# One queue and one place for the load of a layer's weights, in a kernel of two attention blocks on 8 cores

## The chip, the cores and the metric

The kernel runs on 8 NeuronCores of one Trainium2 chip, each with its own part of the data. Each core has five instruction streams: TensorE (PE, matmul), VectorE (DVE), ScalarE (ACT), GpSimd (POOL) and SyncE (SP, here only for issuing transfers). Sixteen DMA engines per core move data between HBM and SBUF, and within SBUF. The metric is the device time of the slowest core in microseconds. Three runs of the kernel before took 94.34, 94.84 and 95.09 us, so the median is 94.84 us.

## The reference, cut to what matters

The input is x of shape (4, 512, 128). Two branches read its layer norm, and their results are added to x.

```python
x = L0_attn_x
xn = _layernorm(x)
x = x + attn(xn, Wqkv, Wout, head_scales, head_dirs) + ffn(xn, wqkv, ..., wo, ln_g, ln_b, w1, b1, w2, b2)

# attn, "main": 8 heads of 16, causal over 512 tokens
scores = einsum('bhqd,bhkd->bhqk', q, k) * scale + head_scales * q_proj * k_proj
out = softmax(where(causal, scores, -inf)) @ v @ Wout

# ffn, "window": 2 layers, each
q, k, v = split(shift_token(x) @ wqkv)          # 8 heads of 64
q, k = rotary_xpos(l2norm(q) * qs, l2norm(k) * ksc)
x = x + local_attention(q, k, v) @ wo           # windows of 64, one window back
h = layernorm(shift_token(x)) * lg + lb
a, g = split(h @ w1 + b1)
x = x + (a * gelu(g)) @ w2 + b2
```

The weights `wo`, `w1` and `w2` of one layer are what the text calls a layer's weights.

## The kernel before

Each core computes 320 rows of one batch entry (with the tokens ahead of them that attention needs). Nothing passes between cores. The windowed branch works on token tiles of 128: layer 0 has tiles n = 0, 1, 2 and layer 1 has n = 3, 4, 5. For each tile the steps are `qkv n w` (projection), `rope`, `add`, `sums`, `log`, `newton`, `norm` (norm and rotation of q and k), `ropeT` (transposes), `mask` and `score`, `max`, `exp`, `weights`, `wT`, `pv`; then per layer and chunk of rows `wo`, `centre`, `var`, `rstd`, `mlp`, `w2`. The main branch (`mqkv`, `split`, `mmax`, `mmaxT`, `mexp`, `mpv`, `mden`, `out0`) is woven between them. It works on stacks: q and k are each split into three bf16 parts (`part`), and twelve small SBUF-to-SBUF transfers, six into `stq` and six into `stk`, lay these parts under one another. The first matmul that reads the stacks is `mmax 0 0`; it waits until all twelve have landed.

The order is written out by hand in one list, `ORDER`. Each engine walks through this list and carries out its own part of each step, so an engine's instructions stand in the order of the list, and semaphores keep the data right. A number behind `@` is the PSUM bank, a letter behind `/` the engine. Steps called `load k` are loads from HBM; all of them are issued by SyncE. SyncE also issues the stacks' transfers (`stacks`, in the steps `mqkv` and `split`, L862) and copies of values between partitions (`ve`, in the steps `v`, L894 and L899). Each of those waits on SyncE for what it copies, and everything behind it in SyncE's order waits with it.

`load 13` brings the weights of layer 0, `lay[:, 0, :]` (L845, 789 KB, rows of 1578 fp32 numbers). In the list it stands behind `v 2` (SyncE waits there for the values of the third tile) and behind `load 18` (rows of x), and ahead of `load 15` (`cf`, constants) and later `load 16` (`Wf` of layer 1). The first reader is `wo 0 0` on TensorE, which waits for `oT` (the output of attention of the first two tiles, copied by VectorE in `pv`) and for `s_lay[0]`. `load 14` brings the weights of layer 1 later in the program.

On ScalarE, `log 0` is a logarithm and an exponential (L989, L991) that give the first tile's reciprocal norms; VectorE's `newton 0` reads them. Behind it in ScalarE's order come `v 0` (copy of the values to `va`), the copy of the first part of the keys (`mqkv 1`), the second part of the queries (`split 0`, L974), and the squares of `qkv 1 0`. GpSimd takes the second part of the queries for `split 0` (L935) and then works on `add` (L662) and `norm` (L671).

Of the kernel before, what the change touches and what calls it, by code (L numbers as in the profile page):

```python
# [20 lines left out]
U16 = mybir.dt.uint16  # L21
# [6 lines left out]
B, T, D = 4, 512, 128  # L28
# [10 lines left out]
KPAD = MD * len(TERMS)  # L39
KMAX = KPAD + 2  # L40
KM = KMAX + 3
# [3 lines left out]
INNER = FH * FD  # L45
# [8 lines left out]
OWN = 320  # L54
# [6 lines left out]
CHUNKS = [(0, 2, 96, 1), (192, 1, 128, 2)]  # L61
NCK = len(CHUNKS)
# [142 lines left out]
ORDER = """  # L205
stats 0, load 0, stats 1, load 1, load 2, xn 0, xT 0@0, qkv 0 0@1, load 5, load 3, load 9, xn 1, load 4, load 6,
neg 0, tables 0 0/D, norm 0 0, xcopy 0, load 8, rope 0 0, xT 1@2, add 0 0/D, load 11, xcopy 1/A, qkv 0 1@3, geo,
load 12, sums 0, tables 0 2/D, mqkv 0@4, log 0, qkv 0 2@5, v 0, newton 0, tables 0 1/D, rope 0 1, mqkv 1@6, split 0,
qkv 1 0@0, rope 1 0, rope 1 1, add 0 1, qkv 1 1@1, sums 1, ropeT 0 0@2, qkv 1 2@4, mqkv 2@5, qkv 2 0@3, norm 0 1,
mask 0 0@6, add 1 1/D, add 1 0, mask 0 1@2, ropeT 0 1@0, log 1, split 1, newton 1, max 0 0, mask 1 0@5, qkv 2 1@1,  # L210
v 1, score 0, mask 1 1@0, exp 0 0, max 0 1, norm 1 0, qkv 2 2@4, norm 1 1, add 2 1, rope 2 1, ropeT 1 0@6,
ropeT 1 1@1, norm 2 0, norm 2 1, rope 2 0, log 2, sums 2, exp 0 1, add 2 0/D, mask 2 0@3, score 1, newton 2,
max 1 0, mask 2 1@6, max 1 1, weights 0 0, v 2, mmax 0 0@1, load 18, mmax 0 1@2, ropeT 2 0/D@4, weights 1 0,
exp 1 0, ropeT 2 1/D@1, load 13, mmax 0 2@5, tables 1 0, load 15, weights 1 1/D, mmax 0 3@2, exp 1 1, wT 0 0@4,
max 2 0, score 2, tables 1 1, max 2 1, wT 1 0@1, neg 1, wT 1 1@0, mmax 0 4@5, pv 0 0/D@4, pv 1 0/D@2, exp 2 0,
weights 2 0, mmax 0 5@1, mmax 0 6@0, weights 2 1, mmax 1 0@5, wo 0 0@4, exp 2 1, wT 2 0@3, mmax 1 1@2, load 16,
mmax 1 2@1, centre 0 0/D@6, wT 2 1@0, tables 1 2, mmax 1 3@5, var 0 0@4, mmax 1 4@3, pv 2 0@2, rstd 0 0@1,
# [17 lines left out]
def parse(text):  # L235
    steps, engine, bank = [], {}, {}
    for words in text.replace("\n", " ").split(","):
# [7 lines left out]
        if b:  # L245
# [10 lines left out]
FILLS = ("xT", "mqkv", "qkv", "ropeT", "mask", "wT", "pv", "wo", "centre", "var", "rstd", "mlp", "w2", "outx",  # L256
         "mmax", "mmaxT", "mexp", "mden")
BANKS = 7


FIRST_ZEROS = 15
# [62 lines left out]
def build(nc, x_first, x_rest, x_rows, Wqkv, wqkv, in_first, in_after, rope, layers, tail, consts, masks, stack_rows, out):  # L324
# [15 lines left out]
    for st in steps:  # L340
        kind, key, n = {"add": "sum", "norm": "qk", "weights": "wn"}.get(st[0], st[0]), st[1:], 1
# [4 lines left out]
        elif kind == "ropeT":  # L346
            kind, key = ("kT" if st[2] or packed(st[1]) else "qT"), st[1:2]
        elif kind == "mqkv":
            kind, key = ("part0", st[1:]) if st[1] < 2 else ("mv", ())
        elif kind == "centre":  # L350
            kind = "cen"
# [4 lines left out]
    with ExitStack() as ctx:  # L356
# [9 lines left out]
        cf = sb("cf", [P, N_F32, P])  # L366
        cb = sb("cb", [P, N_BF16, P], BF16)
        xi = sb("xi", [P, 2, D])
        identf, identb = xi[:, 1, :], cb[:, IDENTB, :]
        zero = sb("zero", [P, 1, P], BF16)  # L370
        Wm = sb("Wm", [P, 3 * D])

        tl = sb("tl", [P, 3, D])
        WoE, b2row = tl[:, 0:2, :], tl[:, 2, :]
        first = sb("first", [P, N_FIRST])
        after = sb("after", [P, N_NEXT])
# [8 lines left out]
        Wf = sb("Wf", [P, DEPTH, 3 * INNER])  # L385

        lay = sb("lay", [P, DEPTH, N_LAYER])
# [4 lines left out]
        rp = sb("rp", [P, NTW - 1, 2, 2, HALF])  # L392
# [6 lines left out]
        xtok = sb("xtok", [P, NT - 1, D])  # L399
        xres = sb("xres", [P, N_SLICES, D])  # L400
# [13 lines left out]
        stq = sb("stq", [P, MH, OWN], BF16)  # L414
        stk = sb("stk", [P, MH, T], BF16)
# [39 lines left out]
        s_consts = sem("consts_in")  # L455
        s_main = sem("main_in")
        s_masks = sem("masks_in")
        s_neg = sem("qk_scales_turned")
        s_first = sem("first_in")
        s_after = sem("next_in")  # L460
        s_rope_rest = sem("rope_rest_in")
        s_wf = [sem(f"win_qkv_in{w}") for w in range(3)]
        s_lay = [sem(f"layer_weights_in{l}") for l in range(DEPTH)]
        s_wf1 = sem("win_qkv_in_next")
# [138 lines left out]
        def rows_of(a, j):  # L603

            first, k, wd, _ = CHUNKS[j]
            return a[first:first + k * wd].rearrange("(t p) d -> p t d", p=wd)
# [6 lines left out]
        def slots(j):  # L613
            ks = [k for k, _ in slices_of(j)]
            return slice(ks[0], ks[-1] + 1)
# [191 lines left out]
        def rows_plus_bias(eng):  # L807
# [3 lines left out]
            for j in range(NCK):  # L811
                at = xres[0:CHUNKS[j][2], slots(j), :]
                eng.tensor_tensor(at, at, b2row[0:CHUNKS[j][2], :].rearrange("p (a d) -> p a d", a=1)
                                  .to_broadcast([CHUNKS[j][2], CHUNKS[j][1], D]), ALU.add).then_inc(s_rows, 1)

        block = ctx.enter_context(nc.Block())

        @block.sync
        def _(sp):
            def load(sp, k):  # L820

                if k == 0:
                    sp.dma_start(xi[:, :, :], x_first).then_inc(s_x[0], 16)
                elif k == 1:
                    sp.dma_start(xtok[:, :, :], x_rest).then_inc(s_x[1], 16)
                elif k < 5:
                    w = k - 2
                    sp.dma_start(Wf[:, 0, INNER * w:INNER * (w + 1)], wqkv[0, :, INNER * w:INNER * (w + 1)])\
                        .then_inc(s_wf[w], 16)
                elif k == 5:  # L830
                    sp.dma_start(first[:, :], in_first).then_inc(s_first, 16)
                elif k == 6:
                    sp.dma_start(rp[:, :, :, :, :], rope).then_inc(s_rope_rest, 16)
                elif k == 8:
                    sp.dma_start(after[:, :], in_after).then_inc(s_after, 16)
                elif k == 9:
                    sp.dma_start(Wm[:, :], Wqkv).then_inc(s_main, 16)
                elif k == 11:
                    sp.dma_start(cb[:, :, :].bitcast(U16), masks).then_inc(s_masks, 16)
                elif k == 12:  # L840
                    sp.dma_start(stk[KPAD:KM, :, :].bitcast(U16), stack_rows[0:KM - KPAD]).then_inc(s_rows_in, 16)
                    sp.dma_start(stq[KPAD:KMAX, :, :].bitcast(U16), stack_rows[KM - KPAD:, :, 0:OWN]).then_inc(s_rows_in, 16)
                elif k < 15:
                    l = k - 13
                    sp.dma_start(lay[:, l, :], layers[l]).then_inc(s_lay[l], 16)  # L845
                elif k == 15:
                    sp.dma_start(cf[:, :, :], consts).then_inc(s_consts, 16)
                elif k == 16:
                    sp.dma_start(Wf[:, 1, :], wqkv[1]).then_inc(s_wf1, 16)
                elif k == 17:  # L850
                    sp.dma_start(tl[:, :, :], tail).then_inc(s_tail, 16)
                else:
                    assert k == 18
                    for j in range(NCK):
                        sp.dma_start(xres[0:CHUNKS[j][2], slots(j), :], rows_of(x_rows, j)).then_inc(s_xr, 16)  # L855

            def stacks(w, p, sem_, n):

                sp.wait_ge(sem_, n)
                for r_, term in enumerate(TERMS):  # L860
                    if term[w] == p:
                        sp.dma_start((stq, stk)[w][MD * r_:MD * (r_ + 1), :, :], part[:, w, p, cols(w)])\  # L862
                            .then_inc(s_stk, 16)

            for st in steps:
                kind = st[0]

                if kind == "mqkv" and st[1] < 2:
                    stacks(st[1], 0, *ready("part0", st[1]))
                elif kind == "split":  # L870
                    w = st[1]
                    stacks(w, 1, s_p1, w + 1)
                    stacks(w, 2, s_p2, w + 1)
                elif kind == "load":
                    load(sp, st[1])
                elif kind == "mmaxT":

                    sp.wait_ge(s_mmT, 1)
                    for i in range(2):
                        sp.dma_start(stq[KMAX:KM, :, P * i:P * i + P], mmT[N_MAX * i:N_MAX * (i + 1), :])\  # L880
                            .then_inc(s_mst, 16)
                    for a in range(2):
                        sp.dma_start(stq[KMAX:KM, a:MH:2, 2 * P:OWN],
                                     mmT[2 * N_MAX:3 * N_MAX:2, WIN * a:WIN * a + WIN]).then_inc(s_mst, 16)
                elif kind == "v":

                    n = st[1]
                    l, t = tile_of(n)
                    i = t - TILE0
                    sp.wait_ge(*ready("v", n))  # L890
                    if i:
                        if l:
                            sp.wait_ge(done["pv"], valued(n - NTW))
                        sp.dma_start(ve[0:WIN, i, :, :], va[0:WIN, i, :, :]).then_inc(s_ve[i], 16)  # L894
                    if i + 1 < NTW:
                        if l:
                            sp.wait_ge(done["pv"], valued(n - NTW + 1))
                        if not packed(n):
                            sp.dma_start(ve[WIN:P, i + 1, :, :], va[WIN:P, i, :, :]).then_inc(s_ve[i + 1], 16)  # L899
                        else:  # L900
                            for a in range(2):
                                sp.dma_start(ve[WIN:P, 1, FH // 2 * a:FH // 2 * (a + 1), :], vp[WIN * a:WIN * a + WIN, :, :])\
                                    .then_inc(s_ve[1], 16)
                elif kind == "out":
                    j = st[1]
                    sp.wait_ge(s_yo, j + 1)
                    sp.dma_start(rows_of(out, j), yo[0:CHUNKS[j][2], slots(j), :]).then_inc(s_out, 16)
            sp.wait_ge(s_out, 16 * NCK)
# [48 lines left out]
        def _(act):  # L957
# [10 lines left out]
            table(EXP_LOG)  # L968
            for st in steps:
                kind = st[0]  # L970
                if kind == "split":
                    w = st[1]
                    act.wait_ge(s_re, w + 1)
                    act.activation(part[:, w, 1, cols(w)], rest[:, w, cols(w)], ACT.Copy).then_inc(s_p1, 1)  # L974
# [700 lines left out]
```

## Time and profile before

| | before |
|---|---|
| median of 3 runs | 94.84 us (94.34 to 95.09) |
| the profiled execution | 94.93 us |
| its span on the slowest core (core 1) | 93.1 us |
| spans of the 8 cores | 91.3 to 93.1 us |
| granted TensorE clock | 1.000 on every core |
| PE busy | 86.6 us (93%) |
| DVE busy | 75.6 us (81%) |
| ACT busy | 56.7 us (61%) |
| POOL busy | 33.7 us (36%) |
| DMA packets of the data queue | 5424, 7.58 MB, 34.4% of 16 engines |

How to read it: the span runs from the first to the last instruction of a core; the time of the run adds about 1.8 us around it. PE includes dummy matmuls on a tile of zeros (`acc<-zero`), so that a busy PE is not always useful work. In the rows, a time is in us from the start of the span. "x4" is a count of instructions. The brackets at the end of a row hold the idle time of the engine just before it and what ended it. The wait for a DMA that is named in a bracket was ended by the landing of that transfer.

### The profile page before, as it was taken

How to read it: one execution, taken by the hardware profiler on the slowest of the kernel's cores; microseconds unless marked ns; L12 is line 12 of the kernel's file. 1: busy time of each engine (PE TensorE's matmuls, PEld its weight loads, DVE VectorE, ACT ScalarE, POOL GpSimd, SP SyncE). 2: the span in 40 equal slices, each digit the busy share in tenths (PEclk: the TensorE clock that was granted, in tenths of full speed). 3: DMA queues.
4: the chain of work that ended last, by engine and by line, in shares of the span. 5: the costliest groups of instructions: out<-in, count | busy, mean ns of one | idle time of the engine just before them, and what ended most of it. 6: DMA issues, size and time to landing. Idle time of an engine off the chain costs nothing.

```text
span 93.1 us, 2542 instructions; the slowest of 8 cores (91.3 to 93.1 us)
## 1 busy us (share of the span) xinstructions
PE 86.6 (93%) x871; PEld 60.4 (65%) x871; DVE 75.6 (81%) x187; ACT 56.7 (61%) x176; POOL 33.7 (36%) x44
## 2 busy tenths in 40 slices
PE   5979999999999995999997999999999999999990
PEld 2326354543555883877976865667679677999980
DVE  0268999999989999496578799999999999944751
ACT  5004458478489496156521898999999892508520
POOL 4221007948949435702020228185642400032000
PEclk9999999999999999999999999999999999999999
DMA  1889605993654689400000002860004200000002
GB/s 48 97 242 314 227 6 144 173 115 70 144 86 112 87 198 314 163 0 7 0 0 0 3 11 67 189 260 0 11 0 83 71 0 0 0 7 0 0 0 70
DMA packets 5436, 7.73 MB, mean 83 GB/s; under 512 B 731, under 2 KB 4203, under 8 KB 5419
## 3 DMA queue, kind: packets, MB, share of 16 engines
q1 hardware_dynamic: 5424, 7.58, 34.4%
q8 instruction: 7, 0.11, 0.6%
q14 instruction: 5, 0.04, 0.2%
HBM read 5.07 MB, written 0.16 MB: 56 GB/s over the span
## 4 chain that ended last, share of the span: by engine, by line
PE 60%; DMA 13%; DVE 11%; ACT 5%; issue 4%; POOL 2%; SPq 2%; DVEq 0%; POOLq 0%; ACTq 0%
PE ps L1305 47%; DMA lay<-in_layers 9%; PE acc L1305 5%; DVE turns L1181 5%; DMA xtok<-in_x_rest 4%; PE ps L1425 3%; PE ps L1379 3%; DVE ss L1149 3%; POOL turns L671 2%; ACT L965 1%; SPq L855 1%; ACT sq L1014 1%; PE ps L1326 1%; ACT gl L1045 1%; ACT pw L1030 1%
## 5 line engine op out<-in xcount | busy, mean ns | idle before, releaser
L1305 PE MATMUL ps<-Wf,xs 128*64 128x128 f32 (+1 forms) x60 | 16.5, 432 | 0.6 <-DVE xs L1263 0.6
L671 POOL TENSOR_TENSOR turns<-turns,rn 128x512 f32<-128x512 f32 (+1 forms) x10 | 10.5, 1061 | 14.6 <-DVE rn L1167 14.4
L1030 ACT ACTIVATE pw<-ps,wmx 128x128 f32<-128x128 f32 (+1 forms) x40 | 13.9, 378 | 0.5 <-DVE wmx L1207 0.4
L1305 PE MATMUL acc<-zero 128*128 128x512 bf16 x36 | 11.3, 441 | 1.0 <-DVE zero L1064 1.0
L1181 DVE TENSOR_TENSOR turns<-ps,rt 128x1024 f32<-128x1024 f32 (+1 forms) x10 | 11.3, 1162 | 0.0
L1305 PE MATMUL ps<-cb 128*128 128x128 bf16 (+5 forms) x72 | 11.1, 258 | 0.0
L1014 ACT ACTIVATE sq<-ps 128x512 f32<-128x512 f32 (+1 forms) x11 | 6.2, 574 | 5.1 <-PE ps L1305 5.1
L662 POOL TENSOR_TENSOR turns<-turns 128x512 f32<-128x512 f32 x6 | 7.6, 1273 | 4.6 <-DVE turns L1181 4.6
L949 POOL TENSOR_TENSOR rl<-vl,mhalf 128x2 f32<-128x2 f32 (+1 forms) x4 | 2.5, 629 | 18.1 <-DVE vl L1233 18.1
L1305 PEld LDWEIGHTS ps<-Wf,xs 128*64 128x64 f32 (+1 forms) x60 | 6.4, 161 | 4.1 <-issue 3.5
L1030 ACT ACTIVATION_READ_ACCUMULATOR pw<-ps,wmx 128x1 f32 x40 | 8.9, 223 | 0.0
L1274 DVE TENSOR_REDUCE mmx<-ps 128x1 f32<-128x448 f32 (+2 forms) x14 | 8.7, 638 | 0.0
L632 ACT ACTIVATE pT<-ps 128x512 f32<-128x512 f32 x8 | 4.6, 605 | 5.9 <-PE ps L1425 5.7
L1305 PE MATMUL ps<-hc,lay 128*128 128x192 f32 (+3 forms) x48 | 7.7, 305 | 0.0
L1305 PEld LDWEIGHTS acc<-zero 128*128 128x128 bf16 x36 | 3.7, 111 | 6.0 <-issue 3.8
L1053 ACT ACTIVATE pm<-ps 128x512 f32<-128x512 f32 (+1 forms) x16 | 7.5, 570 | 0.0
L1252 DVE SCALAR_TENSOR_TENSOR gl<-ps,first,gl 128x192 f32<-128x192 f32 (+3 forms) x12 | 4.6, 382 | 2.9 <-ACT gl L1045 2.5
L1305 PEld LDWEIGHTS ps<-cb 128*128 128x128 bf16 (+2 forms) x72 | 5.4, 101 | 2.3 <-issue 2.0
L1149 DVE TENSOR_REDUCE ss<-sq 128x8 f32<-128x512 f32 (+1 forms) x11 | 6.7, 650 | 0.0
L740 POOL TENSOR_TENSOR pw<-pw,wrec 128x512 f32<-128x512 f32 (+1 forms) x6 | 5.8, 968 | 2.6 <-DVE wrec L1214 2.6
L1379 PE MATMUL ps<-xi,turns 128*128 128x128 f32 x42 | 6.5, 279 | 0.2 <-POOL turns L671 0.2
L1207 DVE TENSOR_REDUCE wmx<-ps 128x4 f32<-128x512 f32 (+2 forms) x12 | 6.4, 571 | 0.3 <-PE ps L1305 0.2
(132 smaller groups left out, 187.8 us busy)
## 6 DMA issues: line engine op xcount, KB each, us to landing
lay<-in_layers SPq DMA_DIRECT2D x2, 789.0 KB, 6.3
ve<-va SPq DMA_DIRECT2D x7, 128.0 KB, 2.4
Wf<-in_wqkv SPq DMA_DIRECT2D x3, 256.0 KB, 6.0
stk<-part SPq DMA_DIRECT2D x6, 128.0 KB, 3.9
Wf<-in_wqkv SPq DMA_DIRECT2D x1, 768.0 KB, 10.1
stq<-part SPq DMA_DIRECT2D x6, 80.0 KB, 3.2
after<-in_after SPq DMA_DIRECT2D x1, 224.0 KB, 7.4
cb<-in_masks SPq DMA_DIRECT2D x1, 224.0 KB, 7.1
```

The lines of the kernel that those rows point to most:

```text
L662: eng.tensor_tensor(cos, cos, sin[:, :, ::-1, :], ALU.add)\
L671: eng.tensor_tensor(qk[:, b, hs, :], qk[:, b, hs, :], rn[:, b, hs].rearrange("p (h a) -> p h a", a=1).to_broadcast([P, hs.stop - hs.start, ...
L740: eng.tensor_tensor(at, at, wrec[:, b, blocks(a)].rearrange("p (c a) -> p c a", a=1).to_broadcast([P, NP, k]), ALU.mult).then_inc(made_by( ...
L1014: act.activation(sq[:, n % 2, hs, :], bank(st)[:, 0:FD * (hs.stop - hs.start)] .rearrange("p (h d) -> p h d", d=FD), ACT.Square)\
L1030: act.activation(at, src[:, keys_of(n) * c:keys_of(n) * (c + 1)], ACT.Exp, bias=wmx[:, b, k:k + 1], accum_out=wsum[:, b, k:k + 1]).then_in ...
L1053: act.activation(pm[:, k, 0:exp_width(k)], bank(st)[:, 0:exp_width(k)], ACT.Exp).then_inc(s_pm, 1)
L1149: dve.tensor_reduce(ss[:, b, hs], sq[:, b, hs, :], AX.X, ALU.add).then_inc(s_ss, 1)
L1181: dve.tensor_tensor(turns[:, b, :, hs, :], raw.rearrange("p (k h d) -> p k h d", k=1, d=FD).to_broadcast([P, 2, many, FD]), rope_table(n, ...
L1207: dve.tensor_reduce(wmx[:, b, k:k + e], src, AX.X, ALU.max, negate=True).then_inc(s_wmx, 1)
L1274: dve.tensor_reduce(mmx[:, to:to + n], src, AX.X, ALU.max, negate=True).then_inc(s_mmx, 1)
L1305: return pe.matmul(o, a, b, start=start, stop=stop)
L1379: i = pe.transpose(o[:, P * c:P * c + P], qk[:, n % 2, h:h + 2, :].rearrange("p h d -> p (h d)"), identf)
```

## The change

The load of layer 0's weights (`load 13`) is issued by ScalarE in place of SyncE. Its place in the list moves from behind `ropeT 2 1` to behind `log 0`. To let two engines share the code, the function `load` is taken out of SyncE's block and gets the engine as an argument; it is otherwise the same, and line numbers behind it move by a few lines. `load 14` and all others stay on SyncE.

```diff
-load 12, sums 0, tables 0 2/D, mqkv 0@4, log 0, qkv 0 2@5, v 0, newton 0, tables 0 1/D, rope 0 1, mqkv 1@6, split 0,
+load 12, sums 0, tables 0 2/D, mqkv 0@4, log 0, load 13, qkv 0 2@5, v 0, newton 0, tables 0 1/D, rope 0 1, mqkv 1@6, split 0,
...
-exp 1 0, ropeT 2 1/D@1, load 13, mmax 0 2@5, tables 1 0, load 15, weights 1 1/D, mmax 0 3@2, exp 1 1, wT 0 0@4,
+exp 1 0, ropeT 2 1/D@1, mmax 0 2@5, tables 1 0, load 15, weights 1 1/D, mmax 0 3@2, exp 1 1, wT 0 0@4,
...
+ACT_LOADS = (13,)
...
         @block.sync
-                elif kind == "load":
+                elif kind == "load" and st[1] not in ACT_LOADS:
                     load(sp, st[1])
...
         @block.scalar
             for st in steps:
                 kind = st[0]
-                if kind == "split":
+                if kind == "load" and st[1] in ACT_LOADS:
+                    load(act, st[1])
+                elif kind == "split":
```

The order of SyncE's instructions around the old place, before the change. `ve<-va` are copies of values, `xres` the rows of x, `Wf` (128x1536) the projection of layer 1.

```order
L862 DMA stk<-part 16x8x512 x3
L894 DMA ve<-va 64x512
L899 DMA ve<-va 64x512
L894 DMA ve<-va 64x512
L855 DMA xres<-in_x_rows 96x2x128
L855 DMA xres<-in_x_rows 128x128
L845 DMA lay<-in_layers 128x1578
L847 DMA cf<-in_consts 128x256
L849 DMA Wf<-in_wqkv 128x1536
L880 DMA stq<-mmT 3x8x128 x2
```

The same place after the change:

```order
L864 DMA stk<-part 16x8x512 x3
L896 DMA ve<-va 64x512
L901 DMA ve<-va 64x512
L896 DMA ve<-va 64x512
L853 DMA xres<-in_x_rows 96x2x128
L853 DMA xres<-in_x_rows 128x128
L845 DMA cf<-in_consts 128x256
L847 DMA Wf<-in_wqkv 128x1536
L882 DMA stq<-mmT 3x8x128 x2
```

The row of `lay` is gone, and `cf` and `Wf` have moved up by one.

ScalarE's order around the new place, before the change. `part<-ps` are the first parts of the main branch, `part<-rest` the second, `rln` and `rn` the step `log 0`.

```order
L632 ACTIVATE part<-ps 128x320
L989 ACTIVATE rln<-ssc 128x12
L991 ACTIVATE rn<-rln 128x12
L632 ACTIVATE va<-ps 128x512
L632 ACTIVATE part<-ps 128x512
L974 ACTIVATE part<-rest 128x320
L1014 ACTIVATE sq<-ps 128x512 x2
```

And after the change:

```order
L634 ACTIVATE part<-ps 128x320
L993 ACTIVATE rln<-ssc 128x12
L995 ACTIVATE rn<-rln 128x12
L843 DMA lay<-in_layers 128x1578
L634 ACTIVATE va<-ps 128x512
L634 ACTIVATE part<-ps 128x512
L978 ACTIVATE part<-rest 128x320
L1018 ACTIVATE sq<-ps 128x512 x2
```

The DMA issue stands between the exponential of `log 0` and the copy of the first values. No other instruction has moved on ScalarE.

## Rows read from the trace of the kernel before

**Rows 1.** Timeline, PE of core 1: start us, us, what, [idle before <-releaser]

```profile
27.25 0.36 PE L1305 MATMUL ps<-stk,stq 98*128 98x448 bf16 x1
...
37.23 1.54 PE L1305 MATMUL ps<-oT,lay 128*128 128x192 f32 x8 [1.05 <-DMA lay<-in_layers]
```

**Rows 2.** Chain of work that ended last, core 1: start us, us, what

```profile
29.18 7.92 DMA lay<-in_layers
```

**Rows 3.** Timeline, PE of cores 2, 4 and 7, with each core's span

```profile
core 2 of [0, 1, 2, 3, 4, 5, 6, 7], span 92.4 us
27.77 0.35 PE L1305 MATMUL ps<-stk,stq 98*128 98x448 bf16 x1 [0.21 <-issue]
...
36.59 1.05 PE L1305 MATMUL ps<-oT,lay 128*128 128x192 f32 x5 [0.15 <-DMA lay<-in_layers]
core 4 of [0, 1, 2, 3, 4, 5, 6, 7], span 92.2 us
27.26 0.35 PE L1305 MATMUL ps<-stk,stq 98*128 98x448 bf16 x1 [0.34 <-issue]
...
36.43 1.21 PE L1305 MATMUL ps<-oT,lay 128*128 128x192 f32 x6 [0.65 <-DMA lay<-in_layers]
core 7 of [0, 1, 2, 3, 4, 5, 6, 7], span 92.4 us
...
36.46 1.21 PE L1305 MATMUL ps<-oT,lay 128*128 128x192 f32 x6 [0.45 <-DMA lay<-in_layers]
```

**Rows 4.** Timeline, SP: three rows of core 1, then core 2, then core 4

```profile
21.80 1.41 SPq L862 DMA_DIRECT2D stk<-part  x1
23.26 0.58 SPq L862 DMA_DIRECT2D stk<-part  x1
29.18 0.43 SPq L845 DMA_DIRECT2D lay<-in_layers  x1
...
22.04 1.80 SPq L862 DMA_DIRECT2D stk<-part  x1
...
21.40 1.94 SPq L862 DMA_DIRECT2D stk<-part  x1
```

**Rows 5.** DMA issues, us to landing: last `stk`; `lay` at 29.18; `lay` at 58.15

```profile
stk<-part SPq DMA_DIRECT2D x1, 128.0 KB, 3.8
...
lay<-in_layers SPq DMA_DIRECT2D x1, 789.0 KB, 7.9
...
lay<-in_layers SPq DMA_DIRECT2D x1, 789.0 KB, 4.8
```

**Rows 6.** Stretches, core 1: engines' busy us; last three: clock, DMA share, GB/s

```profile
14.00:17.00 3.00, 3.00 (x12) 1.51 (x12) 2.93 (x7) 2.36 (x6) 2.47 (x3) 1.00 0.63 156
17.00:21.00 4.00, 4.00 (x33) 1.97 (x35) 3.93 (x8) 2.56 (x6) 2.55 (x3) 1.00 1.03 135
21.00:24.00 3.00, 2.99 (x27) 1.25 (x17) 2.85 (x6) 1.86 (x7) 2.73 (x3) 1.00 0.28 62
...
59.30:62.30 3.00, 3.00 (x40) 2.18 (x39) 2.90 (x8) 2.95 (x9) 1.39 (x2) 1.00 0.84 272
```

**Rows 7.** DMA queues, core 1, 21.15 to 21.25 us: packets, MB, share

```profile
q8 instruction: 1, 0.02, 102.1%
```

**Rows 8.** Timeline, core 1, around ScalarE's new issue: ACT, then POOL, then PE

```profile
13.50 0.58 ACT L632 ACTIVATE va<-ps 128x512 f32<-128x512 f32 x1
...
14.52 0.46 ACT L974 ACTIVATE part<-rest 128x320 bf16<-128x320 f32 x1
...
17.77 0.60 ACT L632 ACTIVATE mv<-ps 128x512 f32<-128x512 f32 x1 [1.16 <-PE ps L1305]
...
15.22 0.79 POOL L935 TENSOR_TENSOR part<-rest,part 128x320 bf16<-128x320 f32 x1
...
17.41 1.04 POOL L671 TENSOR_TENSOR turns<-turns,rn 128x512 f32<-128x512 f32 x1
...
18.70 0.66 PE L1379 MATMUL ps<-xi,turns 128*128 128x128 f32 x4
```

**Rows 9.** Timeline, DVE of core 1

```profile
38.81 0.74 DVE L1225 TENSOR_TENSOR xa<-ps,xs 64x192 f32<-64x192 f32 x2 [1.11 <-PE ps L1305]
```

More of the change, by code:

```diff
@@ L814, in rows_plus_bias, with load @@
                                   .to_broadcast([CHUNKS[j][2], CHUNKS[j][1], D]), ALU.add).then_inc(s_rows, 1)
+        def load(eng, k):
+            if k == 0:
+                eng.dma_start(xi[:, :, :], x_first).then_inc(s_x[0], 16)
+            elif k == 1:
+                eng.dma_start(xtok[:, :, :], x_rest).then_inc(s_x[1], 16)
+            elif k < 5:
+                w = k - 2
+                eng.dma_start(Wf[:, 0, INNER * w:INNER * (w + 1)], wqkv[0, :, INNER * w:INNER * (w + 1)])\
+                    .then_inc(s_wf[w], 16)
+            elif k == 5:
+                eng.dma_start(first[:, :], in_first).then_inc(s_first, 16)
+            elif k == 6:
+                eng.dma_start(rp[:, :, :, :, :], rope).then_inc(s_rope_rest, 16)
+            elif k == 8:
+                eng.dma_start(after[:, :], in_after).then_inc(s_after, 16)
+            elif k == 9:
+                eng.dma_start(Wm[:, :], Wqkv).then_inc(s_main, 16)
+            elif k == 11:
+                eng.dma_start(cb[:, :, :].bitcast(U16), masks).then_inc(s_masks, 16)
+            elif k == 12:
+                eng.dma_start(stk[KPAD:KM, :, :].bitcast(U16), stack_rows[0:KM - KPAD]).then_inc(s_rows_in, 16)
+                eng.dma_start(stq[KPAD:KMAX, :, :].bitcast(U16), stack_rows[KM - KPAD:, :, 0:OWN]).then_inc(s_rows_in, 16)
+            elif k < 15:
+                l = k - 13
+                eng.dma_start(lay[:, l, :], layers[l]).then_inc(s_lay[l], 16)
+            elif k == 15:
+                eng.dma_start(cf[:, :, :], consts).then_inc(s_consts, 16)
+            elif k == 16:
+                eng.dma_start(Wf[:, 1, :], wqkv[1]).then_inc(s_wf1, 16)
+            elif k == 17:
+                eng.dma_start(tl[:, :, :], tail).then_inc(s_tail, 16)
+            else:
+                assert k == 18
+                for j in range(NCK):
+                    eng.dma_start(xres[0:CHUNKS[j][2], slots(j), :], rows_of(x_rows, j)).then_inc(s_xr, 16)
         block = ctx.enter_context(nc.Block())
@@ L819, in _ @@
         def _(sp):
[L820 to L855, printed above, removed]
             def stacks(w, p, sem_, n):
```

## The prediction, made before the changed kernel was run

> **What bounds the kernel now.** I began with the profile's page: TensorE is busy 93% of the span, VectorE 81%, ScalarE 61%, and the one transfer with a large share of the chain that ended last is the load of a layer's weights (`lay`). Then the timeline of TensorE on the slowest core, core 1: from 27 to 48 us its instructions follow one another, with one real hole. It is idle for 1.05 us ahead of the matmuls that read `lay` (`wo 0 0`), and they start at 37.23 us [rows 1]. The chain shows why: the load was issued at 29.18 us and needed 7.92 us to land [rows 2]. It is issued that late because of its place in SyncE's order: behind the copies of the third tile's values and the rows of x. Nothing it loads is computed by the kernel.
>
> The time of a run is that of the slowest core, so the other cores had to be read too. There the same wait is 0.15 us on core 2 (span 92.4), 0.65 us on core 4 (92.2) and 0.45 us on core 7 (92.4) [rows 3]. And a second thing shows on cores 2 and 4: TensorE is idle 0.21 and 0.34 us ahead of its first matmul on `stk`,`stq` (`mmax 0 0`) [rows 3]. The view calls it "issue", but that matmul waits for every piece of the stacks. On core 4 the second transfer of the last burst was being issued from 21.40 us for 1.94 us, so the last one begins at about 23.34 [rows 4]; with the 3.8 us to landing that core 1's last one took [rows 5], it lands at about 27.15, and the matmul starts at 27.26 [rows 3]. So the stacks are the late thing there. On core 1 the last one is issued at 23.26 [rows 4] and lands at about 27.06; the matmul starts at 27.25 [rows 1], without a wait. That is 0.19 us of room on core 1 and none on cores 2 and 4. In short: the stacks decide when TensorE passes 27 us, and the weights decide when it passes 37 us.
>
> **The change, part by part.** *The load leaves SyncE.* SyncE saves one issue of 0.43 us [rows 4], and the two loads behind it (`cf`, and the second layer's `Wf`) go that much earlier and without 789 KB ahead of them. TensorE was not waiting for either on core 1, so this is worth nothing by itself.
>
> *The load is issued by ScalarE behind `log 0`*, that is, between the exponential of the first norm and the copy of the first values, which starts at 13.50 us [rows 8]. Even with the 7.9 us of today it lands before 22 us, some 14 us ahead of its use; with the 4.8 us that the second layer's load takes from issue to landing [rows 5] it lands near 18.5. The wait for `lay` is gone on every core: 1.05, 0.15, 0.65 and 0.45 us.
>
> *What is gained behind it.* VectorE waited 1.11 us for TensorE at 38.81 us [rows 9], just what TensorE lost, and had finished its reductions before; so the two move forward together, and I keep the whole 1.05 us on core 1. Later stretches have VectorE, ScalarE and TensorE waiting only for each other, which moves rigidly.
>
> *ScalarE's time.* The trace has no DMA issue on ScalarE. The nearest row is SyncE's issue of the same load, 0.43 us [rows 4]; from above, the longest issue here is 1.94 us [rows 4]. I take 0.43, since that row is the same transfer with nothing else in it. Four instructions stand behind it before ScalarE next waits: the copies of values and of the keys' first part, the second part of the queries, and squares. The tightest is the second part (`part<-rest`), which starts at 14.52 and ends at 14.98. GpSimd takes it up at 15.22, which leaves 0.24 us; GpSimd's norm of 17.41 then ends at 18.45, ahead of TensorE's transposes at 18.70, which leaves another 0.25 [rows 8]. Up to 0.49 us of delay costs nothing, and ScalarE itself recovers in the 1.16 us that it idles before 17.77 [rows 8]. So 0.43 us costs nothing; 1.94 us would cost at most 1.45 us on TensorE.
>
> *The transfer's new neighbours.* This is the part that can take the gain back. At 29 us the load ran beside row loads and copies that had time. At 14 to 21 us the DMA engines carry the stacks: their mean busy share is 0.63 from 14 to 17 us and 1.03 from 17 to 21 us, then 0.28 from 21 to 24 us [rows 6]. The load's own need: with little beside it (59.3 to 62.3 us) the second layer's load shows a share of 0.84 over 3.0 us, so 2.5 us of all engines [rows 6]. Free ahead of 21 us are 3 x 0.37 = 1.1 us; so 1.4 us of work is pushed past 21 us. From 21 to 24 us, 3 x 0.72 = 2.2 us are free, enough to drain it before the last burst's transfers need the engines. Lower bound of the delay of the last `stk`: 0. Upper bound: the whole 1.4 us.
>
> Between these ends stands one observation. SyncE's issue at 21.80 us takes 1.41 us where its neighbour takes 0.58, and on cores 2 and 4 it takes 1.80 and 1.94 us [rows 4]. Just there one packet of instructions is fetched over the same DMA engines [rows 7]. The issue seems to last until that fetch is through, and a fetch in a queue with 1.4 us of extra work will be slower. The nearest rows are the other cores' own values. If it goes to 1.94 us everywhere, core 1 is later by 0.53 and has 0.19 of room: 93.1 - 1.05 + 0.34 = 92.4; core 2 is later by 0.14: 92.4 - 0.15 + 0.14 = 92.4; core 7 by at most 0.53: 92.4 - 0.45 + 0.53 = 92.5. If instead each core is later by 0.5, core 2 has no room and is the slowest: 92.4 - 0.15 + 0.5 = 92.75. The slowest core goes from 93.1 to 92.5 or to 92.75, a gain of 0.35 to 0.6 us, and I take 0.5. The profiled execution took 94.93 us (span 93.1 and 1.8 around it), 0.1 above the median of 94.84. So the time is 94.84 - 0.5 = 94.3 us.
>
> **A page against the trace.** The rows show 0.43 us for SyncE's issue of this load and 7.9 against 4.8 us from issue to landing [rows 4, 5]. The Trainium skill, in "DMA: Bandwidth & Descriptors", section "Issuing engines are not separate DMA queues", says that transfers issued by different engines end on the same 16 DMA engines and interleave, and that a second issuer only saves issue time. By it the other queue is worth 0.4 us of SyncE's time and nothing else. The trace so far agrees: the gain in the sum comes from the earlier place, and it has a price in the stacks.
>
> **The rivals.**
> *No delay of the stacks.* The backlog drains in the 2.2 us that are free after 21 us, and the fetch is unharmed. For it: no stack transfer before 21 us is needed before 27 us. Core 1 ends at 93.1 - 1.05 = 92.05, core 2 at 92.4 - 0.15 = 92.25, core 7 at 91.95. The slowest is 92.25: a gain of 0.85 us, 94.0 us.
> *The stacks become the bound and the kernel is slower.* The load's rows of 6.3 KB stand between the stacks' small pieces, the full 1.4 us goes in front of the last burst, and TensorE waits at `mmax 0 0` on every core. Core 2 ends at 92.4 - 0.15 + 1.4 = 93.65, so 0.55 us later than today: 95.4 us. It decides once the delay is over 0.85 us, where core 2 reaches 93.1. For it: a share already at 1.03 from 17 to 21 us [rows 6], and cores that already wait. Against: the time free from 21 to 24 us. The same page, in "Queues, rings and completion order", says that each DMA engine takes turns between the queues packet by packet; by that rule the load finishes early and the stacks' own queue carries the backlog, which fits the sum of 1.4 us but not more.
> *ScalarE's issue is long.* With 1.0 us instead of 0.43, TensorE is late by 0.5 us at 18.70. The stacks are then late together with it, since ScalarE makes their parts. Core 1 ends at 92.55, core 2 at 92.75: 94.5 us, hardly to be told from my forecast by the time alone.
> *The load was not the only thing to wait for.* If `wo 0 0` waited for `oT` as well, the gain would shrink. VectorE's copies to `oT` belong to `pv`, over before 36 us, and the wait is put down to `lay` alone [rows 1]. I give it little.
>
> **How the numbers follow.** Forecast, a delay of the stacks of some tenths: 0.55, 94.3 us. No delay: 0.17, 94.0 us. Delay above 0.85 us: 0.18, 94.9 to 95.4 us. ScalarE late: 0.07. Another wait at once: 0.03, 94.6 us. The range from 93.8 to 95.3 takes in the first two cases with their spread of runs (94.34 to 95.09 before) and most of the third. About 1% is what a measurement of this kernel can tell from no change. Faster by over 1% means below 93.9, which needs no delay at all and a little luck: 0.12. Slower by over 1% means above 95.8, beyond the bound of 1.4 us: 0.08, for a mechanism that I priced too low. The rest, 0.80, lies within 1%.
>
> **What would show it.** Right: no idle time ahead of the matmuls on `lay` near 36 us on any core; a DMA issue of about 0.43 us on ScalarE near 13.5 us; ScalarE's wait before 17.77 us shortened by about as much; idle time ahead of `mmax 0 0` on more cores than today, of a few tenths; the issue at 21.80 us longer than 1.41 us. Wrong: `mmax 0 0` late by over 0.85 us (the second rival), or on time on all cores (the first); TensorE late already at its transposes near 18.7 us (ScalarE); or a wait at 36 us under another name.

## The result, and the profile after

| | before | after |
|---|---|---|
| median | 94.68 us (94.04 to 95.09, 6 runs) | 99.88 us (98.42 to 100.75, 6 runs) |
| ratio, 95% interval | | 1.044 (1.040 to 1.049) |
| the profiled execution | 94.93 us | 98.42 us |
| spans of cores 0 to 7 | 91.5, 93.1, 92.4, 91.6, 92.2, 91.3, 92.5, 92.4 | 92.8, 95.8, 96.2, 92.5, 96.4, 92.8, 96.6, 91.3 |
| granted TensorE clock | 1.000 on all | 0.980 to 0.982 on cores 1, 2, 4, 6; 1.000 on the others |

The kernel is 4.4% slower; I had forecast 94.3 us. The ratio compares the fast executions alone (within 1.5% of the fastest, and with neither half of the chip slower than the other) and leaves out three of the six of the changed kernel (99.91, 100.63 and 100.75 us), so that it is smaller than the 5.5% between the medians.

The chain of work of the slowest core after, core 6, in order of time (start us, us, what) no longer holds a load:

```profile
26.24 1.25 PE ps L1309 x34
27.49 3.32 issue
30.81 1.12 PE ps L1309 x4
```

In its place stand 3.32 us of "issue" ahead of the first matmul on the stacks (`mmax 0 0`). TensorE's timeline says the same on core 1, the one shown before, and behind it on core 7, the least hurt; the rows answer to [rows 1, 3]:

```profile
core 1 of [0, 1, 2, 3, 4, 5, 6, 7], span 95.8 us
30.09 0.53 PE L1309 MATMUL ps<-stk,stq 98*128 98x448 bf16 x1 [3.05 <-issue]
...
39.70 1.54 PE L1309 MATMUL ps<-oT,lay 128*128 128x192 f32 x8
```

```profile
26.86 0.35 PE L1309 MATMUL ps<-stk,stq 98*128 98x448 bf16 x1 [0.47 <-issue]
```

The matmul on `lay` has no bracket: the wait that the change was to remove is gone. The matmul on the stacks starts at 30.09 us where it started at 27.25 [rows 1]. Over the eight cores its idle time is 1.69, 3.05, 2.70, 1.16, 2.95, 1.06, 3.32 and 0.47 us. Cores 1, 2, 4 and 6, with the long ones, are the four with spans of 95.8 us and more and a clock below 1.000.

SyncE did not issue late. Its timeline on core 1, and the landing of that last transfer (KB, us from issue to landing), answer to [rows 4, 5]:

```profile
21.53 0.58 SPq L864 DMA_DIRECT2D stk<-part  x1
...
22.18 0.56 SPq L864 DMA_DIRECT2D stk<-part  x1
```

```profile
stk<-part SPq DMA_DIRECT2D x1, 128.0 KB, 7.8
```

The last stack copy was issued at 22.18 us, 1.08 us earlier than before (23.26), but took 7.8 us to land in place of 3.8: 29.98 us, and TensorE went on at 30.09. The page's list of issues, that of core 6, shows it for all of them (op, count, KB each, median us to landing); before, on core 1, the medians were 3.9 for `stk` and 3.2 for `stq`:

```profile
lay<-in_layers ACTq DMA_DIRECT2D x1, 789.0 KB, 6.2
...
stk<-part SPq DMA_DIRECT2D x6, 128.0 KB, 7.3
...
stq<-part SPq DMA_DIRECT2D x6, 80.0 KB, 7.0
```

The queues of core 1 between 14.2 and 19.5 us after (packets, MB, share of 16 engines; q10 is ScalarE's queue, q1 SyncE's):

```profile
q10 hardware_dynamic: 135, 0.76, 68.8%
q1 hardware_dynamic: 323, 0.26, 27.3%
```

and the same stretch of the kernel before:

```profile
q1 hardware_dynamic: 1000, 0.80, 80.5%
```

The load took the place of two thirds of the stack copies' packets. The stretches of core 1 after, with the columns of [rows 6] (the last three: clock, DMA share, GB/s):

```profile
14.00:17.00 3.00, 3.00 (x14) 1.75 (x13) 3.00 (x5) 2.33 (x6) 2.67 (x3) 1.00 1.02 163
17.00:21.00 4.00, 4.00 (x36) 1.86 (x34) 3.90 (x9) 2.83 (x7) 2.37 (x4) 1.00 1.05 220
21.00:24.00 3.00, 2.99 (x18) 1.19 (x12) 2.89 (x5) 1.63 (x7) 3.00 (x3) 1.00 1.17 145
24.00:27.00 3.00, 3.00 (x44) 1.58 (x42) 2.66 (x9) 2.55 (x9) 1.64 (x3) 1.00 1.12 148
27.00:30.00 3.00, 0.04 (x2) 0.00 (x0) 1.27 (x3) 2.60 (x15) 2.78 (x3) 0.93 0.82 157
30.00:33.40 3.40, 3.31 (x15) 2.24 (x16) 1.93 (x4) 0.52 (x4) 0.00 (x0) 0.56 0.95 195
```

and one stretch of core 1 before that goes with them:

```profile
24.00:27.00 3.00, 3.00 (x46) 1.70 (x44) 2.84 (x8) 2.31 (x9) 1.65 (x2) 1.00 0.92 166
```

From 14 to 21 us the engines moved 3 x 163 + 4 x 220 = 1369 KB. The load is 808 KB of it (789 in the profile's unit of 1024 bytes), so 561 KB of copies, where before it was 3 x 156 + 4 x 135 = 1008 KB [rows 6]. At 21 us the copies are 447 KB behind. From there to 27 us the engines are never free (1.17 from 21 to 24 us in place of the 0.28 of before), yet they move only some 146 GB/s. They make good a part: 3 x 145 + 3 x 148 = 879 KB from 21 to 27 us, against 3 x 62 + 3 x 166 = 684 KB before. So 252 KB are still behind at 27 us, when the matmul ran before, and at 146 GB/s these are 1.7 us, my estimate of what the bytes alone cost. The measured delay of the matmul is 2.84 us. What makes up the other 1.1 us is open: from 27 to 30 us the mean share is 0.82, so some engines have free time while the last copies are still on their way.

The last row of the changed kernel shows the second loss. Behind the idle time the granted clock is 0.56 of full speed over 3.4 us, that is, mostly the lower level of 1.2 GHz. The first matmul takes 0.53 us where it took 0.36. From `mmax 0 0` to the matmul on `lay` core 1 needs 39.70 - 30.09 = 9.61 us; a core that starts this stretch as late but at the full clock needs 8.24 (below). So core 1 pays 2.84 us of lateness and 9.61 - 8.24 = 1.4 us of clock. It gets back 0.7 us, since the same stretch took 8.93 us before without its wait and takes 8.24 when it starts late (probably because the other engines are ahead by then), and it regains the wait of 1.05 us: 93.1 + 2.84 + 1.4 - 0.7 - 1.05 = 95.6, with 95.8 measured.

### The profile page after: what moved, and what is told of

Same layout as the page of the kernel before. It is cut to its first block, busy times and chain, and to the rows that moved or that the text cites. A ratio compares the mean times of both kernels' runs of the same rounds, so it can differ in the third digit from the quotient of the medians.

```text
span 96.6 us, 2542 instructions; the slowest of 8 cores (91.3 to 96.6 us)
## 1 busy us (share of the span) xinstructions
PE 88.4 (92%) x871; PEld 61.7 (64%) x871; DVE 76.0 (79%) x187; ACT 56.8 (59%) x176; POOL 33.7 (35%) x44
## 4 chain that ended last, share of the span: by engine, by line
PE 75%; issue 7%; DVE 7%; ACT 6%; POOL 2%; ACTq 0%; DVEq 0%; POOLq 0%
PE ps L1309 52%; PE acc L1309 13%; PE ps L1383 6%; PE ps L1429 3%; DVE turns L1185 3%; POOL turns L673 2%; ACT sq L1018 1%; ACT L967 1%; DVE ss L1153 1%; ACT pT L634 1%; ACT gl L1049 1%; ACT pm L1057 1%; ACT xT L634 1%; DVE turns L664 1%; PE ps L1489 1%
## 5 line engine op out<-in xcount | busy, mean ns | idle before, releaser
L1309 PE MATMUL acc<-zero 128*128 128x512 bf16 x36 | 12.9, 494 | 1.0 <-DVE zero L1068 1.0
L1309 PE MATMUL ps<-stk,stq 98*128 98x448 bf16 (+2 forms) x24 | 5.6, 341 | 3.3 <-issue 3.3
L1383 PE MATMUL ps<-xi,turns 128*128 128x128 f32 x42 | 7.0, 294 | 0.2
L1383 PEld LDWEIGHTS ps<-xi,turns 128*128 128x128 f32 x42 | 5.2, 153 | 2.7 <-issue 1.8
```

Of the source, the lines that this page charges most:

```text
L1309: return pe.matmul(o, a, b, start=start, stop=stop)
L1383: i = pe.transpose(o[:, P * c:P * c + P], qk[:, n % 2, h:h + 2, :].rearrange("p h d -> p (h d)"), identf)
```

## Experiments

The theory: the load's bytes stand in front of the stack copies, which therefore land late; the idle time then lowers the clock. Rivals: ScalarE's issue delays ScalarE; the use of a second queue starves the first; long rows shut out short ones; the clock is of no account. Times are medians beside the kernel before on the same chip, and ratios have 95% intervals. The diffs are against the changed kernel; its list of steps is cut to the lines that differ.

**A sliver by ScalarE's queue.**

The first 8 columns become a load of their own, number 7, which ScalarE issues; the rest (load 13) goes by SyncE at the old place. `ACT_LOADS` becomes `(7,)`, and TensorE waits for both parts; the cut leaves these lines out.

```diff
-load 12, sums 0, tables 0 2/D, mqkv 0@4, log 0, load 13, qkv 0 2@5, v 0, newton 0, tables 0 1/D, rope 0 1, mqkv 1@6, split 0,
+load 12, sums 0, tables 0 2/D, mqkv 0@4, log 0, load 7, qkv 0 2@5, v 0, newton 0, tables 0 1/D, rope 0 1, mqkv 1@6, split 0,
-exp 1 0, ropeT 2 1/D@1, mmax 0 2@5, tables 1 0, load 15, weights 1 1/D, mmax 0 3@2, exp 1 1, wT 0 0@4,
+exp 1 0, ropeT 2 1/D@1, load 13, mmax 0 2@5, tables 1 0, load 15, weights 1 1/D, mmax 0 3@2, exp 1 1, wT 0 0@4,
...
+            elif k == 7:
+                eng.dma_start(lay[:, 0, 0:8], layers[0, :, 0:8]).then_inc(s_lay[0], 16)
+            elif k == 13:
+                eng.dma_start(lay[:, 0, 8:N_LAYER], layers[0, :, 8:N_LAYER]).then_inc(s_lay[0], 16)
```

> ScalarE's queue is used at the new place, but only for the first 8 of the 1578 columns (4 KB); the rest of the weights goes by SyncE at the old place. Theory (the transfer's bytes stand before the stacks' copies): nothing stands before them, so the time is that of the kernel before, 94.7 us, within 0.5 us, with no more than 0.4 us idle ahead of the first matmul on the stacks and a clock of 1.000. Rival (ScalarE's issue, or the mere use of a second queue, makes the stacks late): still at 97 us or more, with the idle time ahead of that matmul.

Measured: 94.37 against 94.26 us, ratio 1.001 (0.998 to 1.004). ScalarE on core 1:

```profile
13.10 0.37 ACTq L842 DMA_DIRECT2D lay<-in_layers  x1
13.52 0.60 ACT L634 ACTIVATE va<-ps 128x512 f32<-128x512 f32 x1 [0.21 <-issue]
...
17.48 0.60 ACT L634 ACTIVATE mv<-ps 128x512 f32<-128x512 f32 x1 [1.16 <-PE ps L1312]
```

The issue costs ScalarE 0.2 us of idle time and the kernel nothing, and no core waits at the stacks. The issue on ScalarE is cleared, and so is the mere use of its queue; whether a large transfer in a second queue does harm is for the third run.

**ScalarE's queue, old place in the list.**

```diff
-load 12, sums 0, tables 0 2/D, mqkv 0@4, log 0, load 13, qkv 0 2@5, v 0, newton 0, tables 0 1/D, rope 0 1, mqkv 1@6, split 0,
+load 12, sums 0, tables 0 2/D, mqkv 0@4, log 0, qkv 0 2@5, v 0, newton 0, tables 0 1/D, rope 0 1, mqkv 1@6, split 0,
-exp 1 0, ropeT 2 1/D@1, mmax 0 2@5, tables 1 0, load 15, weights 1 1/D, mmax 0 3@2, exp 1 1, wT 0 0@4,
+exp 1 0, ropeT 2 1/D@1, load 13, mmax 0 2@5, tables 1 0, load 15, weights 1 1/D, mmax 0 3@2, exp 1 1, wT 0 0@4,
```

> The whole load by ScalarE's queue, but at the old place in the list (issued near 30 us instead of 29.2). Theory: the stacks are as before, on time to 0.4 us, the wait for the weights near 36 us is there again, 0.5 to 2 us: 94.7 to 96 us. Rival (the queue itself costs): 97 us or more with the stacks late. If the queue's own priority helps the load, the wait near 36 us is shorter than the 1.05 us of before and the time is 94.0 to 94.7 us.

Measured: 94.16 against 94.26 us, ratio 0.999 (0.996 to 1.003); no core waits at the stacks. I had expected the wait near 36 us again and 94.7 to 96 us; both missed. I had the issue near 30 us; on core 1 it is at 28.24, since ScalarE does not wait behind the rows of x, and the load lands 6.0 us later, in place of 7.92. The run does not tell whether the other queue or the place ahead of the rows of x makes the landing shorter. The wait near 36 us is gone from all eight cores, and still the kernel is not faster than before by more than the interval.

**SyncE's queue, new place.**

```diff
-ACT_LOADS = (13,)
+ACT_LOADS = ()
```

> The new place in the list, but SyncE's queue. Theory (the place and the bytes decide, not the queue): the load now stands in the same queue ahead of nine of the twelve stack transfers, which land late again; idle time ahead of the first matmul on the stacks of 2 to 3.5 us, a clock below 1.000 on most cores, 97.5 to 100 us. Rival (a second queue, with its own turns on the engines, starves the first): in one queue only the load's own 2.5 to 3.5 us go in front, most of it drains, and the time is 94 to 95.5 us.

Measured: 100.25 against 94.26 us, ratio 1.063 (1.057 to 1.068). The worst core:

```profile
core 3 of [0, 1, 2, 3, 4, 5, 6, 7], span 98.8 us
31.79 0.53 PE L1309 MATMUL ps<-stk,stq 98*128 98x448 bf16 x1 [4.23 <-issue]
```

That is just above the 97.5 to 100 us I had expected. In one queue the loss is at least as large as in two (the medians are 100.25 and 99.88 us). The place made the kernel slow, not the queue.

**Dummy matmuls where TensorE stood idle.**

```diff
-         ("score", 1): 2, ("ropeT", 2, 0): 1, ("ropeT", 2, 1): 2}
+         ("score", 1): 2, ("mmax", 0, 0): 14, ("ropeT", 2, 0): 1, ("ropeT", 2, 1): 2}
```

> The changed kernel with 14 more dummy matmuls on zeros ahead of the first matmul on the stacks, where TensorE now stands idle; at the full clock they are worth 3.0 us of work. Theory (part of the loss is the clock, which falls to half behind the idle time and makes some 3 us of matmuls take twice as long): the clock stays at 1.000 on nearly all cores, and the time falls by 1 to 1.8 us against the changed kernel, to 98 to 99 us. Rival (the clock is of no account, the late stacks alone set the time): no change, 99.5 to 100 us, or slower.

Measured: 96.86 against 94.26 us, ratio 1.028 (1.024 to 1.032), with the clock at 0.997 to 1.000 on all cores. I had expected 98 to 99 us. Against the changed kernel's 1.044 that is 1.6%, or 1.5 us; against the 1.055 of its medians it is 2.7%. The stacks are as late as ever on core 1 (the last `stk` is issued at 22.76 us and lands 7.7 us later, at 30.46), and core 1 now runs

```profile
30.59 0.35 PE L1309 MATMUL ps<-stk,stq 98*128 98x448 bf16 x1
...
38.83 1.54 PE L1309 MATMUL ps<-oT,lay 128*128 128x192 f32 x8
```

that is 8.24 us for what took 9.61 at the lower clock. So of the 4.4% at least 1.6 are the clock. The 2.8 that are left can't all be put down to the stacks by this run, as the dummy matmuls hold TensorE on every core: on cores 0, 2, 4 and 6 the last `stk` lands at 27.1 to 27.9 us, and the first matmul on the stacks starts only at 29.47 to 30.32. On cores 1, 3, 5 and 7 it lands at 30.0 to 30.5, shortly before that matmul (30.33 to 30.61). The 2.8 are the late stacks and the dummy matmuls together. The Trainium skill, in "TensorE: Matmul & The Clock Gate", Part 1, says that a gate sets the clock by how busy TensorE has lately been, between 1.2 and 2.4 GHz. The trace agrees: the four cores with 2.70 us or more of idle time fell, those with 1.69 us or less did not.

**A quarter and a half of the load early.**

As in the first run, but load 7 takes 394 columns, and 789 for the half.

```diff
+            elif k == 7:
+                eng.dma_start(lay[:, 0, 0:394], layers[0, :, 0:394]).then_inc(s_lay[0], 16)
+            elif k == 13:
+                eng.dma_start(lay[:, 0, 394:N_LAYER], layers[0, :, 394:N_LAYER]).then_inc(s_lay[0], 16)
```

> A quarter of the load (394 of 1578 columns) by ScalarE at the new place, the rest by SyncE at the old one. Theory (bytes in front of the stacks' copies): the stacks are late by about a quarter of the 3.3 us seen on the slowest core, 0.4 to 1.0 us idle ahead of their first matmul on the slower cores, the clock stays at 1.000: 94.3 to 95.3 us. Rival (any large transfer of 128 rows at this place starves the other queue for a time that its bytes hardly change): idle time over 2 us and over 97 us.

> Half of the load (789 columns) by ScalarE at the new place, the rest by SyncE at the old one. Theory: idle ahead of the stacks' first matmul of 1.2 to 2.2 us on the slower cores, clock below 1.000 on some of them: 95.5 to 98 us. If there were slack of 2.2 us behind 21 us, as the prediction had it, this kernel would show no delay over 0.4 us and 94.0 to 94.5 us.

Measured: quarter 94.33 us, ratio 0.999 (0.997 to 1.001); half 94.61 us, ratio 1.001 (0.998 to 1.003), against 94.39. But three of the half's ten executions took 96.80, 97.47 and 97.52 us, and the ratio is over the other seven. In each of the three one core alone (3, 7 and 3) has a span of 95.0 to 95.7 us and a clock of 0.979 to 0.982, the signs of the changed kernel's hurt cores; no trace of them was kept. The trace shown is of one that took 94.73 us. Idle time ahead of `mmax 0 0`: quarter, 0.93 us on core 1 and none on the others; half, up to

```profile
28.58 0.35 PE L1312 MATMUL ps<-stk,stq 98*128 98x448 bf16 x1 [1.39 <-issue]
```

on core 3, and 0.31 to 1.03 us on five more. My time for the half (95.5 to 98 us) fits those three and was too high for the other seven, since I forgot what it gains: the wait on the weights near 36 us is gone there too, and pays for the delay. The delay grows with the bytes: at most 0.93, 1.39 and 3.32 us in the traces of a quarter, a half and all. There is slack for the first quarter on most cores and hardly any beyond, and half of the load is on the edge of what costs the clock.

**The whole load early, in six pieces and in two.**

The diff is that of the six pieces; two pieces have a 2 in place of each 6. TensorE waits for all pieces.

```diff
+            elif k == 13:
+                for c in range(0, N_LAYER, N_LAYER // 6):
+                    eng.dma_start(lay[:, 0, c:c + N_LAYER // 6], layers[0, :, c:c + N_LAYER // 6]).then_inc(s_lay[0], 16)
```

> The whole load by ScalarE at the new place, in six transfers of 263 columns (1052-byte rows), so that the other queue could take turns between them. It costs ScalarE six issues of about 0.4 us. Theory that the load's long rows shut out SyncE's queue by turns of unequal size: the stack copies move while the load is under way, and the stacks are late by less than 1.5 us, 95 to 96.5 us or, with ScalarE's 2 us more, up to 97.5. Theory that the total of bytes and packets decides whatever the turns: the stacks are as late as in the changed kernel, 99 to 101 us.

> The whole load by ScalarE at the new place, in two transfers of 789 columns (3156-byte rows), for one more issue of about 0.4 us on ScalarE. All bytes are early, as in the changed kernel, and a row is as long as in the run with half of the load, which had at most 1.39 us idle ahead of the stacks' first matmul. Theory that the bytes decide: 2 to 3.5 us idle on the slower cores, 98.5 to 101 us. Rival that rows of 6312 bytes are what shuts out the stack copies: at most 1.4 us idle, clock at 1.000, 94.5 to 96 us.

Measured: six pieces 97.06 against 94.39 us, ratio 1.027 (1.022 to 1.032); two pieces 99.27 against 94.30 us, ratio 1.049 (1.043 to 1.055). With six, no core waits at the stacks, which looks like a case for turns between the queues. But ScalarE's timeline on core 1 shows that it is none:

```profile
13.58 2.84 ACTq L843 DMA_DIRECT2D lay<-in_layers  x6
16.47 0.60 ACT L634 ACTIVATE va<-ps 128x512 f32<-128x512 f32 x1 [2.68 <-PE ps L1311]
```

The six issues hold ScalarE for 2.84 us, all that comes behind is later by as much, and so are the stack copies (SyncE's second burst is issued from 17.64 us in place of 15.29), when 0.37 of the load's 0.81 MB have passed. All eight cores wait for GpSimd instead, 1.83 or 1.84 us near 21 us. The run is inconclusive on the length of rows. The run with two pieces says more: rows of 3156 bytes, as in the half, all bytes early. Its worst core:

```profile
31.34 0.35 PE L1311 MATMUL ps<-stk,stq 98*128 98x448 bf16 x1 [4.08 <-issue]
```

It is as slow as the changed kernel. The bytes decide, and not that the rows are 6312 bytes long; rows shorter than that of the two pieces were only run together with six issues, and their effect is open.

**Other places for the same load.** Behind the second tile's values by SyncE, behind the third tile's norm by ScalarE, right behind the first loads by SyncE, and behind the second transposes by ScalarE (the diffs stand in this order, and the two by SyncE also have `ACT_LOADS = ()`):

```diff
-v 1, score 0, mask 1 1@0, exp 0 0, max 0 1, norm 1 0, qkv 2 2@4, norm 1 1, add 2 1, rope 2 1, ropeT 1 0@6,
+v 1, load 13, score 0, mask 1 1@0, exp 0 0, max 0 1, norm 1 0, qkv 2 2@4, norm 1 1, add 2 1, rope 2 1, ropeT 1 0@6,
...
-ropeT 1 1@1, norm 2 0, norm 2 1, rope 2 0, log 2, sums 2, exp 0 1, add 2 0/D, mask 2 0@3, score 1, newton 2,
+ropeT 1 1@1, norm 2 0, norm 2 1, rope 2 0, log 2, load 13, sums 2, exp 0 1, add 2 0/D, mask 2 0@3, score 1, newton 2,
...
-load 12, sums 0, tables 0 2/D, mqkv 0@4, log 0, load 13, qkv 0 2@5, v 0, newton 0, tables 0 1/D, rope 0 1, mqkv 1@6, split 0,
+load 12, load 13, sums 0, tables 0 2/D, mqkv 0@4, log 0, qkv 0 2@5, v 0, newton 0, tables 0 1/D, rope 0 1, mqkv 1@6, split 0,
...
-neg 0, tables 0 0/D, norm 0 0, xcopy 0, load 8, rope 0 0, xT 1@2, add 0 0/D, load 11, xcopy 1/A, qkv 0 1@3, geo,
+neg 0, tables 0 0/D, norm 0 0, xcopy 0, load 8, rope 0 0, xT 1@2, load 13, add 0 0/D, load 11, xcopy 1/A, qkv 0 1@3, geo,
```

The first is issued at 25.48 us on its slowest core, core 3, and the last at 8.80 us on core 1.

> SyncE's queue, behind the copies of the second tile's values (issued near 25.1 us, 4 us earlier than before), in the same queue behind all stack copies. Theory: what stands behind the stacks can't delay them; the wait for the weights near 36 us is gone on all cores, the idle time ahead of the stacks' first matmul is as before (0 to 0.4 us): 93.6 to 94.3 us. If it delayed them, over 0.5 us idle there and 94.5 us or more.

> ScalarE's queue, behind the norm of the third tile (issued near 26.3 us), when the last stack copies are still landing. Theory (bytes that overtake the last copies delay them): first packets near 27.5 us, after the last stack copy's; delay of at most 0.3 us, the wait near 36 us gone, 93.7 to 94.5 us. ScalarE's issue in front of its exponentials may cost up to 0.4 us, since it stands on the chain that leads to the third tile's values.

> SyncE's queue, right behind the first loads (load 12), issued near 7 us, into the stretch of 11.6 to 14 us in which the DMA engines idle. Theory: the load is through near 14 us, before most stack copies are issued; the wait for the weights near 36 us is gone and the stacks are late by 0 to 0.8 us: 93.6 to 94.8 us. If it delays the first stack copies by more (its own 2.5 to 3.5 us reach past 14.5 us), the stacks are late by over 1 us and the time is 95 to 98 us.

> ScalarE's queue, 4.5 us ahead of the changed kernel's place: behind ScalarE's part of the second transpose step, where it then waits 1.3 us for VectorE. Issued near 9.3 us, it moves while the DMA engines would idle (11.6 to 14 us). Theory (bytes in front of the stack copies, whatever the queue): done by 14.5 us, idle ahead of the stacks' first matmul under 0.8 us, no wait near 36 us, 93.7 to 94.6 us. Rival (a second queue beside the stacks hurts by itself): 96 us or more.

| place | time, before | ratio |
|---|---|---|
| SyncE, behind `v 1` | 93.97, 94.30 us | 0.996 (0.993 to 0.998) |
| ScalarE, behind `log 2` | 94.17, 94.30 us | 0.997 (0.995 to 1.000) |
| SyncE, behind `load 12` | 93.96, 94.39 us | 0.996 (0.994 to 0.998) |
| ScalarE, behind `xT 1` | 94.24, 94.30 us | 0.999 (0.996 to 1.002) |

One of the 12 executions of the last took 105.25 us, with a clock of 0.83 to 0.90 on cores 4 to 7 alone; the ratio is over the other 11, and its cause is open. The slowest core of the first:

```profile
core 3 of [0, 1, 2, 3, 4, 5, 6, 7], span 92.3 us
27.59 0.36 PE L1309 MATMUL ps<-stk,stq 98*128 98x448 bf16 x1
...
36.44 1.54 PE L1309 MATMUL ps<-oT,lay 128*128 128x192 f32 x8
```

Neither wait is left on any of its cores. Ahead of the stack copies or behind them the load costs nothing, by either queue; among them, as one or two transfers, it costs 4 to 6%. Two of these places beat the kernel before by 0.4%, more than their intervals.

## Why the prediction was wrong, point by point

- **What bounds the kernel** held for the profiled execution: the stacks decide when TensorE passes 27 us, and the weights when it passes 37. It held less for the median, as the last point shows. Core 6, which the prediction did not read, waited 0.83 us for `lay` as well; that changes none of its sums.
- **The load leaves SyncE** and **the load is issued by ScalarE** held: 0.38 us for the issue on core 1, at 13.11 us, against 0.43, and hidden. ScalarE's idle time ahead of the copy of the main values (17.77 us before) was not shortened, though; it is 1.16 us again. The delay was used up in the waits just before it.
- **The wait for `lay` is gone on every core** held.
- **The transfer's new neighbours** is the step that failed, and twice. I took the load's own need as 2.5 us of all engines, from a stretch in which it was nearly alone, and I set the free share behind 21 us (2.2 us) against the excess as if it could be filled at the same price. In fact 447 KB of copies were left at 21 us, and with the engines full they move at 145 to 148 GB/s: 3 us of work in place of 1.4. The free time drained 195 KB of it by 27 us, not all. The row that says this was in my hands: 135 GB/s at a share of 1.03 from 17 to 21 us [rows 6]. The upper bound of the delay, 1.4 us, counted engine time; the bytes of the copies left behind, and the rate at which they move, were not counted at all. The measured delay is 2.84 us on core 1 and 3.89 us on core 6 (26.92 to 30.81 us), and of this the bytes as I count them now explain 1.7 us on core 1.
- **The issue at 21.80 us and the instruction fetch**: the long issue was not there; the last burst was issued in 0.55 to 0.58 us each on core 1, 1.80 us for the three in place of 2.62. On cores 3 and 7 the long issue (1.90 and 1.94 us) is now that of a copy of values behind the burst. The step between my bounds, of 0.5 us, rested on a longer issue, and fell with it.
- **The second rival** named the mechanism and the place; its delay of 1.4 us is half of the 2.84 on core 1, its 95.4 us left out the clock, and its threshold of 0.85 us was passed on seven cores of eight (1.06 to 3.32 us of idle time).
- **The clock** stood in no part of the prediction. Every rival that leaves TensorE idle for long should have had it as a second price; here it is at least 1.6 of the 4.4%.
- **What is gained behind it** was oversized. Kernels with neither wait (behind `v 1`) gain 0.4%, not the 0.85 us of my first rival. Their slowest core has a span of 92.3 us, where I had 92.25; but the profiled execution before took 94.93 us, while the kernel before took 93.83 to 94.97 us beside these runs, with a median of 94.30. The wait of 1.05 us on one core was probably part of what made the profiled execution longer than most. I had taken the gain read from it off the median.

The Trainium skill, in "DMA: Bandwidth & Descriptors", section "Issuing engines are not separate DMA queues", says that transfers issued by different engines end on the same 16 DMA engines. The runs agree: at the same place the load makes the kernel slower by either queue, 6.3% by SyncE's and 4.4% by ScalarE's.

## What to carry to other kernels

Before moving a load into a stretch, look for the small copies there that something waits for, and price the load in their bytes at the rate they have when the engines are full, not in the free share of the engines. Take that price as a lower bound (here 1.7 us of 2.84). A load that is early enough is best put ahead of such a burst or behind it. Where a move can leave TensorE idle for some microseconds, add the clock to the price, and take a wait's worth from several executions or cores, not from the slowest one.

## What I had not expected of the hardware

- Free and full engines move small copies at very different prices. Core 1 shows a share of 0.28 at 62 GB/s from 21 to 24 us before [rows 6], but 1.17 at 145 GB/s after: 4.2 times the share for 2.3 times the bytes.
- In two traces one of each pair of neighbouring cores is hurt and the other less. In the changed kernel's profiled execution cores 1, 2, 4 and 6 have 2.70 to 3.32 us of idle time, and their neighbours 0, 3, 5 and 7 have 0.47 to 1.69. With SyncE's queue it is 1, 3, 4 and 6 (3.15 to 4.62 us) against 0.83 to 1.27. It is no rule: in another execution of the changed kernel (98.50 us) cores 2 and 3 are both hurt, with spans of 96.5 and 96.0 us and a clock of 0.982. In the changed kernel's trace the hurt core is each time the one that issued its load later, counted from the start of its own span (13.11 against 13.00, 13.72 against 13.00, 13.58 against 13.45, 13.57 against 12.48 us); with SyncE's queue this holds for three pairs of four. The Trainium skill, in "HBM Reference", section "Specifications (TRN2)", says that two cores share one domain's bandwidth. The load is read from HBM, but the late copies are not, and no run here separates a shared bandwidth from other causes; it is left open.
- The clock did not fall gradually with the idle time ahead of `mmax 0 0`: cores with 0.19 to 1.69 us of it kept a mean of 0.997 or above, and cores with 2.30 us (core 1 in the run with two pieces) or more had 0.982 or less. But the length of the wait alone does not decide it: in the run with six pieces all eight cores wait 1.83 or 1.84 us near 21 us, and the clock falls on cores 0 and 4 alone (0.63 and 0.61 from 21 to 24 us, a mean of 0.982).
